# One block for attention's end, Wo, cross attention and experts, with the query tiles apart

## The diff under test

The two blocks become one. The late weights are loaded and the context is copied and split during attention. The rounded output is turned as float32, with the rounding constant taken off when it is laid out, so that the separate integer pass goes; tile 1's scaling is done by GpSimd. Each tile has its own residual sum, statistics and normalisation; queries are projected for each tile (128 columns). The normalisation on VectorE uses only a first guess of the inverse root (`seed`); GpSimd computes the correction (`rest`), which is applied to the exponentials' scale and to the experts' gate. Heads 13 to 15 have all their low parts on VectorE. The streamed weights are spread over 56 steps instead of 60, the context projections over 24 instead of 40.

```diff
-STREAM_STEPS = STEPS - 4
+STREAM_STEPS = STEPS - 8
-CTX_AT, CTX_STEPS = TOTAL_AT + 2, STEPS * 5 // 8
+CTX_AT, CTX_STEPS = TOTAL_AT + 2, STEPS * 3 // 8
+LOW_ALONE = HP - 3
+def low_of(h):
+    n = NT if h >= LOW_ALONE else dve_chunks(h)
+    return tuple(range(n)), tuple(range(n, NT))
...
 # VectorE, after attention
-            for t in range(QT):
-                for n in range(2):
-                    add_residual(t, n)
-                    dve.wait_ge(m_free, STEPS + 2 * t + n + 1)
-                    half_stats(dve, ch, norm["bn"][:, t, :], xt[:, t, :], n)
-                combine_stats(dve, ch, norm["mv"][:, t, :], norm["bn"][:, t, :], held[:])
-            va, rs = norm["va"][:], norm["rs"][:]
-            ch.link(dve.tensor_scalar(va, norm["mv"][:, :, 1], EPS, None, ALU.add))
-            rsqrt(dve, ch, rs, va, norm["tmp"][:])
...
+            late_low(0)
+            late_low(1)
+            for n in range(2):
+                add_self(0, n)
+                half_stats(dve, ch, norm["bn"][:, 0, :], xt[:, 0, :], n)
+            seed_of(0, 0)
+            centre(0, 0)
+            centre(0, 1)
+            add_self(1, 0)
+            low_z("ln", 0, 0)
+            low_z("ln", 0, 1)
+            add_self(1, 1)
...
 # GpSimd
+            def rest_of_scale(i, t):
+                own = slice(t, t + 1)
+                va, seed, rest, part = (norm[n][:, own] for n in ("va", "seed", "rest", "part"))
+                pool.wait_ge(seeded, i + 1)
+                ch.link(pool.tensor_tensor(va, va, seed, ALU.mult))
+                ch.link(pool.tensor_tensor(va, va, seed, ALU.mult))
+                ch.link(pool.tensor_scalar(rest, va, -0.5, 1.5, ALU.mult, ALU.add))
+                for _ in range(2):
+                    ch.link(pool.tensor_tensor(part, rest, rest, ALU.mult))
+                    ch.link(pool.tensor_tensor(part, part, va, ALU.mult))
+                    ch.link(pool.tensor_scalar(part, part, -0.5, 1.5, ALU.mult, ALU.add))
+                    ch.link(pool.tensor_tensor(rest, rest, part, ALU.mult))
+                return rest
...
 # TensorE
-            for gp in range(2):
-                for i in range(2):
-                    project_queries(gp, i)
+            for gp in range(3):
+                project_queries(0, gp)
             for s in range(UNITS + OUT):
...
+                if s == 0:
+                    transpose_z("ln", 1)
...
-                if s + 2 < GP:
-                    for i in range(2):
-                        project_queries(s + 2, i)
+                if s == LN3_LOW:
+                    transpose_z("ln3", 0)
+                if s + 3 < UNITS:
+                    project_queries(*divmod(s + 3, GP))
                 if 0 <= s - OUT < UNITS:
                     project_out(s - OUT)
```

More of the change, by code:

```diff
@@ L716 @@
 ST_RING = 4
-T_USES = 2 * G + PAIRS + G - 1 + QT
+T_USES = 2 * G + PAIRS + G - 1
 PIECE = D
@@ new lines, in attend_and_finish @@
+        bw = whole["bw"]
+        early_wq, late_wq = ([p.rearrange("p (g k n) -> p g k n", g=G // 2, k=KC) for p in half]
+                             for half in (parts["wq"], [p[:] for p in keep["late"]]))
+        raw_late = [whole[n][:, i * PIECE:(i + 1) * PIECE] for n in ("wk", "wv") for i in range(2)]
+        spare = [pt[:, i].rearrange("p c q -> p (c q)")[:, j * PIECE:(j + 1) * PIECE] for i in (1, 2) for j in range(2)]
+        wout_places = [keep["heads"][:, i * D:(i + 1) * D] for i in range(KC)] + [Wo[:, i * D:(i + 1) * D] for i in range(KC)]
@@ L867, in _ @@
                 loaded += 1
+            for k in range(KC):
+                load_wout(k)
             sp.wait_ge(whole_in, 16)
+            for t in range(QT):
+                for n in range(2):
+                    half = slice(n * S, (n + 1) * S)
+                    sp.wait_ge(final, 2 * t + n + 1)
+                    sp.dma_start(out[t * P:(t + 1) * P, half], att[:, t, half]).then_inc(stored, 16)
+            sp.wait_ge(stored, 16 * 2 * QT)
         @block.tensor
@@ L957, in fill, with fill_end, x_bank, claim @@
                 keep_warm(pe, num, psC[:], id16[:], keep["heads"][:, 0:S])
+            def fill_end(num, bank):
+                keep_warm(pe, num, bank[:], parts["wq"][0][:, 0:P], parts["wq"][0][:, 0:S])
+            def x_bank(*use):
+                i = x_place[use]
+                if i >= 2:
+                    pe.wait_ge(x_free[i % 2], i // 2)
+                return psX[i % 2]
+            def claim(*use):
+                i, n, bank = place[use]
+                if n > 0:
+                    kind, t, half = bank_uses[i][1][n - 1]
+                    if kind == "rows":
+                        pe.wait_ge(wh_ready, t + 1)
+                    elif kind == "expert":
+                        pe.wait_ge(final, 2 * t + half + 1)
+                    else:
+                        pe.wait_ge(bank_free[i], n)
+                return bank
@@ new lines, in products, with three, turn_tile @@
+            def products(bank, terms, first=True, last=True):
+                for i, (l, r) in enumerate(terms):
+                    mm = pe.matmul(bank, l, r, start=(first and i == 0), stop=(last and i == len(terms) - 1))
+                return mm
+            def three(l, r):
+                return [(l[0], r[0]), (l[0], r[1]), (l[1], r[0])]
+            def turn_tile(kind, t, n, src, ident):
+                bank = x_bank(kind, t, n)
+                for j in range(HC):
+                    k = HC * n + j
+                    mm = pe.transpose(bank[:, j * P:(j + 1) * P], src[:, t, k * P:(k + 1) * P], ident)
+                mm.then_inc(x_full, 1)
@@ new lines, in transpose_y, with project_out_self @@
+            def transpose_y(t, n):
+                if t == 0:
+                    pe.wait_ge(y_dve, n + 1)
+                else:
+                    pe.wait_ge(y_pool, 1)
+                turn_tile("y", t, n, y, idf[:])
+            def project_out_self(t, n):
+                bank = claim("wo", t, n)
+                for k in range(KC):
+                    if k % HC == 0:
+                        wait_turned(pe, ("y", t, k // HC))
+                    mm = pe.matmul(bank[:], oT[:, t, k, :], Wo[:, k * D + n * S:k * D + (n + 1) * S], start=(k == 0), stop=(k == KC - 1))
+                mm.then_inc(wo_full, 1)
@@ new lines, in transpose_z, with project_queries @@
+            def transpose_z(kind, t):
+                for n in range(2):
+                    pe.wait_ge(z_ready, z_place(kind, t, n))
+                    turn_tile(kind, t, n, z, idf[:])
+            def project_queries(t, gp):
+                bank = claim("q", t, gp)
+                for i in range(2):
+                    g = 2 * gp + i
+                    if g >= G - LATES:
+                        pe.wait_ge(late_lo, g - (G - LATES) + 1)
+                    terms = []
+                    for k in range(KC):
+                        terms += three([p[:, g % (G // 2), k, :] for p in (early_wq, late_wq)[g // (G // 2)]],
+                                       [c[:, k, t * P:(t + 1) * P] for c in zT])
+                    for n in range(2):
+                        if gp == 0 and i == 0:
+                            wait_turned(pe, ("ln", t, n))
+                        half = terms[3 * HC * n:3 * HC * (n + 1)]
+                        mm = products(bank[:, i * P:(i + 1) * P], half, first=(n == 0), last=(n == 1))
+                mm.then_inc(q_full, 1)
@@ new lines, in scores_cross @@
+            def scores_cross(u):
+                t, gp = divmod(u, GP)
+                i, n, _ = place["q", t, gp]
+                pe.wait_ge(bank_free[i], n + 1)
+                if u == 0:
+                    pe.wait_ge(fixed, 3)
+                    pe.wait_ge(ctx_hi, len(context_parts))
+                    pe.wait_ge(ctx_lo, len(context_parts))
+                ring_wait(pe, c_free, u, 1)
+                pe.matmul(psU, idb[:], bc(mb[:, t, :], 1, NH), start=True, stop=False)
+                for i in range(2):
+                    g = 2 * gp + i
+                    q = [p[:, g, t * P:(t + 1) * P] for p in qT]
+                    mm = products(psU[:, R * i:R * i + R, :], three(q, [p[:, g] for p in kB]), first=False, last=(i == 1))
+                mm.then_inc(c_full, 1)
@@ new lines, in transpose_p, with weigh_cross @@
+            def transpose_p(u):
+                pe.wait_ge(p_ready, u + 1)
+                bank = x_bank("p", u, 0)
+                for j in range(4):
+                    mm = pe.transpose(bank[:, j * P:(j + 1) * P],
+                                      sc[:, u % 2, 2 * j:2 * j + 2, :].rearrange("p h c -> p (h c)"), idf[:])
+                mm.then_inc(x_full, 1)
+            def weigh_cross(u):
+                t, gp = divmod(u, GP)
+                if u == 0:
+                    pe.wait_ge(t_free, T_USES)
+                wait_turned(pe, ("p", u, 0))
+                ring_wait(pe, v_free, u, 1)
+                for j in range(4):
+                    g = 2 * gp + j // 2
```

(126 more changed lines are left out.)

793 lines of the change are left out of this document (338 added, 455 removed).

## The computation

```python
x = x + attn(layernorm(x), ln_w, ln_b, Wq, Wk, Wv, Wo)            # 32 heads of 32, 8 groups of keys
x = x + xattn(layernorm(x), ctx, ctx, w_q, w_k, w_v, w_out, mask) # scores / sqrt(32), softmax over 64
x = x + ffn(layernorm(x), route_w, A, Bw)                         # top-1 expert of 8, rank 16
# attn: rows are quantised to 8 bits, weights to three values; the output rows are quantised
# again by their own largest magnitude ahead of Wo:
q = clip(round(x * scale), -128, 127) / scale;  scale = 127 / max|x| of the row
# layernorm: (x - mean) / sqrt(var + 1e-5)
```

## Baseline

| what | before |
|---|---|
| time, median of 3 | 290.23 us (289.44 to 290.67) |
| the profiled execution's own time | 289.18 us |
| its span on the slowest core | 287.4 us (cores 282.2 to 287.4) |
| TensorE busy, weight loads | 221.7 us (77%), 138.0 us (48%) |
| VectorE, ScalarE, GpSimd busy | 216.0 us, 157.4 us, 127.7 us |
| granted TensorE clock, median of each die | 0.925, 0.939 |

### Profiler output for the unedited kernel

The page is one execution under the profiler, slowest core; times in us unless marked ns, Lnnn a source line. Parts: engine busy times, 40 slices in busy tenths (PEclk is TensorE's granted clock), DMA queues, the critical chain, the costliest instruction groups (busy, mean ns, idle before and its releaser), DMA issues. The chain is left out here.

```text
span 287.4 us, 5064 instructions; the slowest of 8 cores (282.2 to 287.4 us)
## 1 busy us (share of the span) xinstructions
PE 221.7 (77%) x1969; PEld 138.0 (48%) x1969; DVE 216.0 (75%) x439; ACT 157.4 (55%) x243; POOL 127.7 (44%) x101
## 2 busy tenths in 40 slices
PE   6301279977477577899988895898998989978985
PEld 2001266433233235566665574344687856654561
DVE  0649973699887898996999878567884386595674
ACT  0385655835446897955987682312895563331230
POOL 0002874949202264894899888000009996000000
PEclk9999999999687957975999897799999999999999
DMA  6999997000098122033133400000798000000003
GB/s 126 297 343 292 301 295 261 17 0 0 22 282 288 70 73 77 7 108 102 34 129 78 145 2 2 0 2 0 216 351 314 2 0 2 0 0 2 1 2 146
DMA packets 12380, 31.54 MB, mean 110 GB/s; under 512 B 5186, under 2 KB 5314, under 8 KB 11716
## 3 DMA queue, kind: packets, MB, share of 16 engines
q1 hardware_dynamic: 11008, 31.07, 34.7%
q10 hardware_dynamic: 1348, 0.14, 0.4%
HBM read 30.14 MB, written 1.05 MB: 109 GB/s over the span
## 5 line engine op out<-in xcount | busy, mean ns | idle before, releaser
L1116 POOL TENSOR_TENSOR a_lo<-a_pt 128x512 f16<-128x512 f32 x41 | 51.0, 1261 | 36.1 <-ACT a_pt L1044 35.9
L1135 DVE TENSOR_REDUCE a_nm<-a_psM 128x1 f16<-128x512 f32 x60 | 39.6, 683 | 4.4 <-PE a_psM L894 4.4
L1044 ACT ACTIVATE a_pt<-a_psS 128x512 f32<-128x512 f32 x64 | 36.7, 595 | 11.2 <-PE a_psS L921 10.6
L921 PE MATMUL a_psS<-a_st 97*128 97x512 f16 x64 | 27.9, 436 | 4.1 <-ACT a_pt L1044 3.9
L894 PE MATMUL a_psM<-a_st 96*128 96x512 f16 x60 | 25.9, 448 | 5.6 <-DVE a_nm L1135 5.4
L934 PE MATMUL a_psO<-heads,a_pt 128*128 128x33 f16 x256 | 26.8, 184 | 3.5 <-POOL a_lo L1116 2.1
L934 PEld LDWEIGHTS a_psO<-heads,a_pt 128*128 128x128 bf16 x256 | 22.7, 101 | 8.6 <-issue 3.8
L936 PE MATMUL a_psO<-heads,a_lo 128*128 128x33 f16 x256 | 26.1, 181 | 0.0
L935 PE MATMUL a_psO<-heads,a_pt 128*128 128x32 f16 x256 | 26.1, 181 | 0.0
L935 PEld LDWEIGHTS a_psO<-heads,a_pt 128*128 128x128 bf16 x256 | 21.9, 102 | 6.3 <-issue 2.7
L1598 POOL TENSOR_SCALAR b_raw<-b_raw 128x1024 f32<-128x1024 f32 x8 | 8.5, 1064 | 36.6 <-ACT Wo L1562 36.6
(11 more groups left out here) (286 smaller groups left out, 655.7 us busy)
## 6 DMA issues: line engine op xcount, KB each, us to landing
p_raw_q<-wqT SPq DMA_DIRECT2D x8, 512.0 KB, 23.1
a_raw<-woT SPq DMA_DIRECT2D x8, 512.0 KB, 3.6
b_raw<-wout SPq DMA_DIRECT2D x8, 512.0 KB, 8.4
xt<-x SPq DMA_DIRECT2D x4, 512.0 KB, 9.5
Wo<-wo_nat SPq DMA_DIRECT2D x4, 512.0 KB, 25.0
a_raw<-wq SPq DMA_DIRECT2D x4, 512.0 KB, 6.5
b_raw<-wq SPq DMA_DIRECT2D x4, 512.0 KB, 8.0
p_nat_k<-wk_nat SPq DMA_DIRECT2D x1, 1024.0 KB, 12.7
```

The costliest lines, as they stand in the source:

```text
L921: pe.matmul(psS[step % 2][:], st[0:97, g % ST_RING, 0, c * P:(c + 1) * P], st[0:97, g % ST_RING, 1 + pr, :], start=True, stop=True).then_i ...
L1044: act.activation(pt[:, h % 3, c, :], psS[step % 2][:], ACT.Exp).then_inc(s_free, 1)
L1116: ins = pool.tensor_tensor(lo[:, h % 3, c, :], pt[:, h % 3, c, :], pt_hi[h % 3][:, c, :], ALU.subtract)
L1135: dve.tensor_reduce(nm[:, g % 2, t, pr:pr + 1], bank_of(w)[0][:], AX.X, ALU.max, negate=True).then_inc(m_free, 1)
```

## Measured

New time over old: 0.965, so faster.

The changed kernel takes 0.965 of the time before (95% interval 0.9596 to 0.9704): about 10 us less than 290.2 us, near 280.4 us (its undisturbed runs took 280.1 and 280.6 us). The predicted 278 us was a ratio of 0.958. Both kernels had executions in which the cores of a die ran at a lower clock than the others; these are left out of all comparisons, so that of the profile of the run with both parts undone only cores 4 to 7 are read, its ratio is not relied on, and the run with the low parts shared has no ratio.

The account below looks back on a forecast made before the run. Bounds where the change acts: a serial chain over both query tiles, then TensorE, then a serial chain again. Sum: 1 + 9 + 3.5 - 1 = 12.5 us less, from 290.2 to about 278 us, between 272 and 285.

Parts of the forecast that it names:

- The start, 9 us less: From attention's last division to the first query product: 24.2 us becomes about 15 us, as tile 0 goes alone.
- The middle, nothing: From 204.9 to 267.6 us, mostly products: the late-weight wait goes, tile 1's transposes come in; no gain counted.
- Attention's end, 1 us less: Last low parts of attention: without GpSimd on the last three heads, VectorE has more but short parts; 1 us less.
- The end, 3.5 us less and 1 us back: After the last residual sum: centring starts 3.5 us earlier; routing may wait for GpSimd's correction, taking 1 us back.
- The way to slower: TensorE idles often enough that its clock halves over some 25 us of products: about 293 us; slower given 0.05.

Follow-up runs that it names:

- the run with both parts undone: The changed kernel with both tiles' residual sums and statistics first and the Newton rounds back on VectorE, compared with the kernel before: ratio 1.016.

## Looking back

### Why the prediction was right, and which of its steps were not

The main cause of the 10 us is the stretch from self attention's last division to the first query product, which went from 24.2 to 15.3 us, with a middle that did not give it back (65.5 and 65.9 us) and an end shorter by 2.6 us (16.9 to 14.3 us from the last statistics to the end).

*The start, 9 us less: right, 8.9 us.* The prediction named the tiles apart, the Newton rounds, the second rounding pass and the border of the blocks, without shares. The runs give them. With VectorE taking both tiles' sums first again, the stretch grew by 4.0 us: 2.7 us of order, read on a core whose clock stayed full, and 1.3 us because elsewhere TensorE's clock fell in a wait of 2.5 us. With the Newton rounds back on VectorE alone it grew by only 0.9 us: the centring started 2.2 us later, but TensorE was still on Wo and fill products for 1.3 us of that. With both undone it grew by 6.5 us, of which about 1.7 us are again a fallen clock (eight turning products took 1.97 instead of 1.11 us), so that the two account for about 4.8 us. The remaining 4.1 us or so, an estimate by difference, were not taken apart by a run. By the traces most of them lie between the centring and the first query product, 6.2 us before the change and 2.8 us with both undone at a full clock; there TensorE waited 1.32 us at the border of the blocks and turned both tiles before the change.

*The middle, nothing: right in size, but partly by luck.* The prediction set a wait that goes against work that comes in. It did not see that the new order puts VectorE's chain for each tile right ahead of what TensorE needs next, so that moving the root's correction to GpSimd is what keeps the middle level. With the correction back on VectorE, the middle took 74.6 us instead of 65.9, and the kernel took 1.0009 of the time before: the whole gain was gone. About 5 of these 8.7 us are TensorE's waits (the two longest went from 1.05 to 2.74 us and from 1.40 to 3.64 us); the other 3.6 us are products at a lower clock behind them. That was shown by filling those two waits with products: the granted clock went from 0.77 and 0.71 to 1.00 in the same windows, and the middle to 70.9 us. Not all of the first wait is the rounds' own length: a VectorE operation ahead of it, which GpSimd's work stood beside, took 3.14 instead of 2.06 us. So the parts of the change do not add up: the new order of the work pays nothing with the rounds on VectorE unless TensorE's waits are filled (0.989 of the time before), while the rounds elsewhere pay without the tiles apart at the start (0.977).

*Attention's end, 1 us less: this step failed.* Its ground was that with GpSimd away VectorE's low parts, though more, would be short. From attention's seventh-last division to its last they are shorter (0.87 us on average instead of 1.06 us), but VectorE has 14 of them there instead of 7: 12.1 instead of 7.4 us of work. The stretch went from 19.3 to 19.8 us. The copies that GpSimd now makes beside them are 0.3 us of this half us, and not the reason that the gain of 1 us did not come: without them the stretch took 19.5 us. TensorE's clock is not the reason either: on the core where its mean in this stretch was 0.67 it took as long as on the seven with 0.53. With the low parts shared as before and the copies kept, each behind the part ahead of it, the stretch took 25.2 us. So giving the parts to VectorE alone, with the copies beside them, cost half a us, and made room for context work that stood in the second block before the change.

*The end, 3.5 us less and 1 us back: the net was right, both terms were not.* The prediction took tile 1's first residual sum (267.60 us) for the last one, which starts at 268.93 us. The chain from the first to the centring, 6.08 us before the change, takes 3.39 us after it: 2.7 us, not 3.5. The tiny operations that could go were smaller than predicted: from the end of the aggregation to the centring it was 3.0 us before the change and is 0.4 us after it. And nothing came back: routing's first operation starts at 268.89 us, when VectorE has just finished the low parts of the turned tile, while GpSimd's last correction runs from 268.73 us for 0.19 us. With the rounds on VectorE the end was 1.6 us longer.

*The way to slower, a clock that falls because TensorE idles more often:* behind attention it did not happen in the changed kernel, whose clock on the slowest core is 1.00 in every stretch from 190 to 270 us. In attention's end the clock did fall, from a mean of 0.80 on most cores before the change to 0.53, without a cost that the stretch shows. But it was the right danger: with the rounds on VectorE it fell in the middle and cost 3.6 us. The Trainium skill, page "TensorE: Matmul & The Clock Gate", Part 1, states that TensorE's clock has two levels and returns to the lower one after idling; these traces agree, with 12 products of 512 columns at 4.27 us behind the wait of 3.64 us and at 2.75 us behind the wait of 1.40 us.

In the sum, 12.5 us were predicted and about 10 measured. Of the medians of the cores, the start, middle and end account for 11.2 us; attention's end did not bring its 1 us, and the slowest core of the profiled execution reached attention's end later than the slowest before (183.3 against 180.7 us), which differs as much between cores of one run.

### What to carry to other kernels

When two tiles share a chain, let one go ahead, and then look at what each in-order engine has written ahead of the other engines' next input: a few tiny operations there can cost more than their own length (here 8.7 us in the middle for two tiles' rounds of 2.2 us each). An iteration whose result is only a factor of a row can be applied later, by an engine that is idle, as long as it arrives before its user. To price such a part, undo it alone and read the time by stretches: a total alone would have said here that the rounds are worth the whole gain, and not that most of it sits in a stretch that the change seemed to leave as it was.

### What the hardware showed that I had not expected

Two cores with the same wait of TensorE (2.53 and 2.54 us) came out of it with different clocks: eight turning products took 1.11 us on one and 1.97 us on the other. So the price of such a wait differs from core to core in one execution.

Some of VectorE's operations on float32 in SBUF take 1.7 to 3.5 times as long beside some operations of GpSimd. The centring of tile 0 and of tile 1 after the change, and what GpSimd ran beside the second (timelines):

```profile
194.47 1.00 DVE L1641 TENSOR_SCALAR a_pt<-xt,mv,seed 128x512 f32<-128x512 f32 x2
...
203.71 3.54 DVE L1641 TENSOR_SCALAR a_pt<-xt,mv,seed 128x512 f32<-128x512 f32 x2
207.17 2.06 DVE L1621 SCALAR_TENSOR_TENSOR wq_late_lo<-wv_whole,wq_late_hi 128x1024 f16<-128x1024 f32 x1
```

```profile
203.29 1.41 POOL L1567 TENSOR_SCALAR a_raw<-a_raw 128x1024 f32<-128x1024 f32 x1 [5.29 <-ACT heads L1371]
204.78 2.18 POOL L1568 TENSOR_TENSOR heads<-a_raw,heads 128x1024 f16<-128x1024 f32 x1
206.93 1.23 POOL L1567 TENSOR_SCALAR a_raw<-a_raw 128x1024 f32<-128x1024 f32 x1
208.24 2.98 POOL L1568 TENSOR_TENSOR heads<-a_raw,heads 128x1024 f16<-128x1024 f32 x1
```

The same two operations took 1.00 us and 3.54 us, and VectorE's product of two SBUF inputs 2.06 us instead of 1.22 us just before; TensorE's wait of 1.05 us at 209.6 us comes right behind them. The end of VectorE's operation follows that of GpSimd's: the two centring operations end at 207.25 us, 0.29 us behind GpSimd's product at 206.96 us, and VectorE's product at 209.23 us, 1.07 us behind GpSimd's operation at 208.16 us. With the rounds on VectorE the same product met a longer operation, and again ended 1.08 us behind it (timeline of that run):

```profile
207.66 2.18 POOL L1566 TENSOR_TENSOR heads<-a_raw,heads 128x1024 f16<-128x1024 f32 x1
207.78 3.14 DVE L1615 SCALAR_TENSOR_TENSOR wq_late_lo<-wv_whole,wq_late_hi 128x1024 f16<-128x1024 f32 x1
```

The Trainium skill, page "SBUF — State Buffer", section "SBUF: two separate sides", states that the two engines share a pair of ports which one of them holds for a whole instruction. These ends agree with that; no run here moved GpSimd's work away to test it. GpSimd's 18 context copies, on the other hand, hardly touched VectorE's low parts (0.87 us on average with them, 0.86 us without).
